# First batch of the attention in three rounds of query blocks, with three pairs of tiles prepared ahead and six turns of 16 units

## The edit

The first sequence goes in three rounds: query block 0 (four heads a visit, 32 units), block 1 (two heads a visit, 64 units), blocks 2 and 3 as before. Three pairs are prepared ahead in place of five. The two short rounds are cut in six turns of 16 units (TINY), two and four, each with one pair, so that the first MID turn prepares the same pair as before. A visit of four heads loads q and k with twelve transfers that each hold all four heads. Where a round has one query block, `mix_nodes` sums the blocks of two heads together. (A further kind of turn, BROAD, has tables but is not used.)

```diff
+    FIRST_PHASES = [(0,), (1,), (2, 3)]
     PHASES = [(0, 1), (2, 3)]
-    LEAD = 5
-    N_SHORT, N_MID = 4, 7
+    LEAD = 3
+    TINY, SHORT, MID, BROAD, WIDE = range(5)
+    TURNS = [(2, TINY), (4, TINY), (7, MID)] + [(1, WIDE), (7, MID)] * 3
+    HOSTS = (MID, BROAD, WIDE)
+    ABS_ON_ACT = LEAD + 6
...
-        for phase in PHASES:
+        for phase in (PHASES if b else FIRST_PHASES):
...
-        count, kind = (N_SHORT, SHORT) if r == 0 else (N_MID, MID) if r % 2 else (1, WIDE)
+        count, kind = TURNS[r]
...
-    STORE_AT = (16, 23, 53)
+    STORE_AT = (11, 16, 23, 34, 53)
...
+                    span = slice(heads[0], heads[0] + n)
+                    for at, m, first in Q_ROWS:
+                        for a in range(m):
+                            sp.dma_start(qT[q][(at + a) * HD:(at + a + 1) * HD, 0:n * nq * P].rearrange("d (h s) -> d h s", h=n),
+                                         q_parts[span, :, first + a, t0 * P:(t0 + nq) * P].rearrange("h d s -> d h s")
                                          ).then_inc(qk_loaded[q], 16)
...
-                            if new < LEAD + N_SHORT:
+                            if new < ABS_ON_ACT:
...
+                TINY_AT = (2, 4, None, 5, 6, 7, 9, 10, 13, 14, 11)
                 SHORT_AT = (3, 6, None, 8, 9, 11, 13, 15, 19, 20, 17)
...
+                    weights = recip[:, :].unsqueeze(2).to_broadcast([P, 2 * CH, HD])
+                    if len(phase) == 2:
+                        dve.tensor_tensor(outputs_of(i)[:, (c - 1) * CH:(c + 1) * CH, :], summed[:, :, 0:HD], weights,
+                                          ALU.mult).then_inc(s["o_ready"], 2)
+                        return
+                    both = vo[:, :, :].rearrange("p (b t) (h d) -> p b h t d", b=B, h=H)[:, i // H, i % H - 1:i % H + 1, c * CH:(c + 1) * CH, :]
+                    dve.tensor_tensor(both, summed[:, :, 0:HD].rearrange("p (e t) d -> p e t d", e=2),
+                                      weights.rearrange("p (e t) d -> p e t d", e=2), ALU.mult).then_inc(s["o_ready"], 2)
...
+                PRODUCTS_AT = ({12: (1, 3), 13: (0, 2)}, {18: (1, 3), 20: (0, 2)}, {28: (0,), 29: (1,), 30: (2,), 31: (3,)},
+                               {42: (0,), 43: (1,), 44: (2,), 45: (3,)}, {70: (0,), 74: (1,), 78: (2,), 82: (3,)})
+                SUMS_AT = ({14: 0, 15: 2}, {21: 0, 22: 2}, {29: 0, 30: 1, 31: 2}, {43: 0, 44: 1, 45: 2, 46: 3},
+                           {72: 0, 76: 1, 80: 2, 84: 3})
...
                 SHORT_AT = (1, 4, None, None, 8, 9, 11, 13, 15, 17)
+                TINY_AT = (1, 3, None, None, 5, 6, 8, 9, 10, 11)
```

More of the change, by code:

```diff
@@ L874, in build_attention @@
     TP = T // G
+    FIRST_PHASES = [(0,), (1,), (2, 3)]
     PHASES = [(0, 1), (2, 3)]
-    LEAD = 5
-    SHORT, MID, WIDE = 0, 1, 2
-    N_SHORT, N_MID = 4, 7
+    LEAD = 3
[3 more added lines that the diff above has]
+    ABS_ON_ACT = LEAD + 6
     TAIL = TP - 4
@@ L943, in columns, with merged, loads_until, vals_until @@
         return first[2], last[2] + (CH - last[1]) * P
+    def merged(v):
+        return len(visits[v][0]) > 2
+    def loads_until(v):
+        return sum(12 if merged(w) else 6 * len(visits[w][0]) for w in range(v % 2, v + 1, 2)) * 16
     late_of = {u: n for n, u in enumerate(u for u in range(U) if units[u][3] is not None)}
-    def vals_until(stint):
-        return sum(1 + shape_of(v)[3] // CH for v, e, i in stints[:stint])
+    def vals_until(visit):
+        return sum(len(visits[v][0]) * (1 + shape_of(v)[3] // CH) for v in range(visit))
     NP = max(len(p) for p in pieces)
@@ L964, in build_attention @@
         done = max(u for u in end_of if block_of[u] < blocks_until(post))
-        m = max(free, min(n for n, (start, size, kind) in enumerate(turns) if start > done))
+        m = min(n for n, (start, size, kind) in enumerate(turns) if start > done and n >= free and kind in HOSTS)
         posts[m], free = post, m + 1
-    assert len(posts) == TAIL and max(posts) < len(turns)
+    assert len(TURNS) == len(rounds) - 1 and len(posts) == TAIL and max(posts) < len(turns)
     def new_of(m):
         return LEAD + m if LEAD + m < TP else None
-    STORE_AT = (16, 23, 53)
+    STORE_AT = (11, 16, 23, 34, 53)
     def store_unit(pair):
@@ L1053, in build_attention @@
         NE_BUF = 5
-        BURST = (range(17, 22), (0, *range(24, 32)), range(64, 73))
+        BURST = (range(11, 15), range(17, 22), (0, *range(24, 32)), range(37, 46), range(64, 73))
         ew = [sb(f"ew{n}", [P, 1024]) for n in range(NE_BUF)]
@@ L1150, in load_heads @@
                     sp.wait_ge(s["part_stored"], pairs_for(v) * 64)
[L1151 to L1154, removed]
+                    if not merged(v):
+                        for e, i in enumerate(heads):
+                            for at, m, first in Q_ROWS:
+                                sp.dma_start(qT[q][at * HD:(at + m) * HD, e * nq * P:(e + 1) * nq * P],
+                                             q_parts[i, :, first:first + m, t0 * P:(t0 + nq) * P].rearrange("d a s -> a d s")
+                                             ).then_inc(qk_loaded[q], 16)
+                            for at, m, first in K_ROWS:
+                                sp.dma_start(kT[q][at * HD:(at + m) * HD, e * nk * P:(e + 1) * nk * P],
+                                             k_parts[i, :, first, 0:nk * P].unsqueeze(0).to_broadcast([m, HD, nk * P])
+                                             ).then_inc(qk_loaded[q], 16)
+                        return
+                    span = slice(heads[0], heads[0] + n)
+                    for at, m, first in Q_ROWS:
+                        for a in range(m):
+                            sp.dma_start(qT[q][(at + a) * HD:(at + a + 1) * HD, 0:n * nq * P].rearrange("d (h s) -> d h s", h=n),
+                                         q_parts[span, :, first + a, t0 * P:(t0 + nq) * P].rearrange("h d s -> d h s")
                                          ).then_inc(qk_loaded[q], 16)
-                        for at, m, first in K_ROWS:
-                            sp.dma_start(kT[q][at * HD:(at + m) * HD, e * nk * P:(e + 1) * nk * P],
-                                         k_parts[i, :, first, 0:nk * P].unsqueeze(0).to_broadcast([m, HD, nk * P])
+                    for at, m, first in K_ROWS:
+                        for a in range(m):
+                            sp.dma_start(kT[q][(at + a) * HD:(at + a + 1) * HD, 0:n * nk * P].rearrange("d (h s) -> d h s", h=n),
+                                         k_parts[span, :, first, 0:nk * P].rearrange("h d s -> d h s")
                                          ).then_inc(qk_loaded[q], 16)
@@ L1275, in weigh_values @@
                     tiles = slice(part * CH, part * CH + CH)
-                    pool.wait_ge(s["val_ready"], vals_until(visit_stint[v]) + heads)
+                    pool.wait_ge(s["val_ready"], vals_until(v) + heads)
                     vv = values_of(i)[:, t0:t0 + CH, :]
@@ L1280, in weigh_values, with parts_of @@
                                        ALU.mult).then_inc(s["val_ready"], 1)
+                def parts_of(v):
+                    return len(visits[v][0]) * shape_of(v)[3] // CH
                 def weigh_visit(v):
                     weigh_nodes(v)
-                    for part in range(CH):
+                    for part in range(parts_of(v)):
                         weigh_values(v, part)
@@ L1306, in unit @@
                     v = visit_of[u] + 1
-                    part_at = (2, 3, 8, 9) if len(visits[v - 1][0]) == 2 else (2, 3, 7, 9)
-                    if 1 < v < V and u - first_unit[v - 1] in part_at:
+                    part_at = {(0,): (2, 3, 4, 5), (1,): (2, 3, 4, 5), (2,): (1, 2, 3, 4), (3,): (2, 3, 4, 5),
+                               (0, 1): (2, 3, 8, 9), (2, 3): (2, 3, 7, 9)}[visits[v - 1][1]]
+                    if 1 < v < V and u - first_unit[v - 1] in part_at[:parts_of(v)]:
                         part = part_at.index(u - first_unit[v - 1])
@@ L1312, in unit @@
                         weigh_values(v, part)
-                    if at == (10, 13, 28)[kind] and new is not None:
+                    if at == (6, 10, 13, 19, 28)[kind] and new is not None:
                         add_up(new)
@@ L1433, in lead @@
                         step()
+                TINY_AT = (2, 4, None, 5, 6, 7, 9, 10, 13, 14, 11)
                 SHORT_AT = (3, 6, None, 8, 9, 11, 13, 15, 19, 20, 17)
                 MID_AT = (4, 6, 10, 9, 15, 17, 19, 22, 26, 28, 23)
+                BROAD_AT = (6, 9, 15, 14, 23, 26, 28, 33, 39, 42, 35)
                 WIDE_AT = (6, 12, 18, 17, 22, 38, 44, 52, 66, 68, 55)
@@ L1444, in unit @@
                 def unit(u, at, kind, new, fin, post):
-                    where = (SHORT_AT, MID_AT, WIDE_AT)[kind]
+                    where = (TINY_AT, SHORT_AT, MID_AT, BROAD_AT, WIDE_AT)[kind]
                     if at in where and not (new == LEAD and where.index(at) in AHEAD):
@@ L1539, in angles @@
```

(35 more changed lines are left out.)

## The computation

```python
x = x + 0.5 * ffn(layernorm(x))
x = x + attention(layernorm(x))
x = x + 0.5 * ffn(layernorm(x))

def attention(x):
    q, k, v = (heads of x @ Wq, x @ Wk, x @ Wv)
    node_probs = softmax(heads of x @ Wr)                       # 4 nodes per head
    expected_pos = cumsum(node_probs, axis=2) - node_probs      # over the tokens
    cos, sin = interpolated tables at expected_pos
    cos_w, sin_w = sums over the nodes of node_probs * cos, node_probs * sin
    q_r, k_r = q and k rotated by cos_w, sin_w
    scores = q_r @ k_r.T * SCALE + log(node_probs @ node_probs.T + 1e-08)
    scores = where(causal, scores, -inf)
    return (softmax(scores) @ v) @ Wo
```

## Where the time went without the edit

| what | value |
|---|---|
| time, median of 3 runs | 2760.69 us (2758.44 to 2762.41) |
| the profiled execution's own span | 2768.9 us |
| TensorE matmul busy over the span | 2421.5 us (87%) |
| ScalarE busy | 1709.3 us (62%) |
| VectorE busy | 1628.3 us (59%) |
| GpSimd busy | 931.8 us (34%) |

### Profiler output for the unedited kernel

How to read it: one execution, slowest core, us unless ns; L and a number is a source line. 1 busy time by engine, 2 the same in 40 slices (tenths; PEclk the granted TensorE clock), 3 DMA queues, 4 the chain that set the end, 5 groups by cost and what they waited for, 6 DMA issues and landing times. The chain is left out here.

```text
span 2768.9 us, 102913 instructions
## 1 busy us (share of the span) xinstructions
PE 2421.5 (87%) x45278; PEld 1874.3 (68%) x45278; DVE 1628.3 (59%) x3404; ACT 1709.3 (62%) x2183; POOL 931.8 (34%) x1507
## 2 busy tenths in 40 slices
PE   7288655788999999999999999999999999973886
PEld 4255422566787878887787888778788888742554
DVE  7733189788776776666766656767742111177431
ACT  6222134657778787778778777877777777662221
POOL 1178701223222224422222442222243222111787
PEclk9599966899999999999999999999999999985998
DMA  7545411211212112212112221211121111162554
GB/s 243 170 94 104 72 43 31 71 54 56 63 58 63 48 58 64 71 56 67 55 56 66 71 64 59 64 59 58 59 77 58 49 44 50 53 233 55 102 104 72
DMA packets 185103, 207.18 MB, mean 75 GB/s; under 512 B 35984, under 2 KB 151712, under 8 KB 184480
## 3 DMA queue, kind: packets, MB, share of 16 engines
q1 hardware_dynamic: 158880, 165.60, 19.3%
q0 software_dynamic: 24576, 34.10, 7.6%
q10 hardware_dynamic: 1152, 0.26, 0.0%
HBM read 131.68 MB, written 76.02 MB: 75 GB/s over the span
## 5 line engine op out<-in xcount | busy, mean ns | idle before, releaser
L1820 PEld LDWEIGHTS at_mix<-at_val,at_ew 128*64 128x64 f32 x34816 | 1211.4, 137 | 191.5 <-issue 19.0
L1335 ACT ACTIVATE at_ew<-at_ring 128x1024 f32<-128x1024 f32 (+1 forms) x1280 | 1125.3, 898 | 325.7 <-PE at_ring L1802 318.4
L1820 PE MATMUL at_mix<-at_val,at_ew 128*64 128x68 f32 x34816 | 1248.5, 223 | 1.2 <-DVE at_mixed L1624 0.6
L1802 PE MATMUL at_ring<-at_qT,at_kT 98*64 98x512 bf16 (+3 forms) x5120 | 693.4, 351 | 28.5 <-ACT at_ew L1335 19.3
L1256 POOL TENSOR_SCALAR_AFFINE_SELECT at_ew<-at_ew 128x256 f32<-128x256 f32 x512 | 249.8, 490 | 1021.7 <-ACT at_ew L1335 1019.8
L1624 DVE TENSOR_TENSOR at_mixed<-at_mix,at_prob 128x272 f32<-128x272 f32 x256 | 112.3, 439 | 479.9 <-PE at_mix L1820 478.3
L1802 PEld LDWEIGHTS at_ring<-at_qT,at_kT 98*64 98x64 bf16 x5120 | 223.9, 111 | 87.0 <-ACT at_ew L1335 34.9
L1278 POOL TENSOR_TENSOR at_val<-at_vo,at_val 128x256 f32<-128x256 f32 x384 | 274.7, 736 | 7.5
L356 POOL DMA_INDIRECT out_dram<-ffn_xn,ffn_idx_all x128 | 208.4, 1628 | 53.3 <-issue 35.6
L1885 PE MATMUL at_side<-at_w_all,at_turned 128*64 128x512 f32 (+1 forms) x1024 | 203.5, 543 | 20.4 <-ACT at_turned L1351 16.3
L346 POOL DMA_INDIRECT ffn_xn<-table,ffn_idx_all x128 | 125.1, 977 | 270.6 <-DMA ffn_idx_all<-ffn_idx_hi 232.2
(11 more groups left out here) (249 smaller groups left out, 2706.2 us busy)
## 6 DMA issues: line engine op xcount, KB each, us to landing
table<-ffn_xn SPq DMA_DIRECT2D x32, 512.0 KB, 6.6
q_parts<-at_parts SPq DMA_DIRECT2D x64, 192.0 KB, 2.6
k_parts<-at_parts SPq DMA_DIRECT2D x64, 192.0 KB, 2.9
at_qT<-q_parts SPq DMA_DIRECT2D x128, 96.0 KB
at_kT<-k_parts SPq DMA_DIRECT2D x64, 192.0 KB
ffn_front<-in_L_attn_x_dram SPq DMA_DIRECT2D x16, 512.0 KB, 5.7
ffn_w_in<-in_L_ffn_w_dram SPq DMA_DIRECT2D x32, 256.0 KB
at_xin<-out_dram SPq DMA_DIRECT2D x32, 256.0 KB, 6.5
```

The source lines that it names most:

```text
L1335: act.activation(ew[u % NE_BUF][:, a:b], ring[u % 2][:, a:b], ACT.Exp).then_inc(s["exp_ready"], 1)
L1802: lastm = pe.matmul(ring[u % 2][h:h + HALF, at:at + (CH - t) * P], kT[q][:, kc + j * P + h:kc + j * P + h + HALF], qT[q][:, qc + t * P:qc ...
L1820: m = pe.matmul(mix[block_of[u] % 2][h:h + HALF, t * K * VW:(t + 1) * K * VW], ew[u % NE_BUF][:, col + h:col + h + HALF], val[q][:, tile0 ...
```

## On the chip

The kernel now needs 0.95% more time.

The kernel became slower: 2787.24 us (median of 4 runs, 2785.66 to 2791.64) against 2761.55 us before (here the median of 4 runs), a ratio of 1.0095 with a 95% interval of 1.0082 to 1.0107, some 26 us.

The account below looks back on a forecast made before the run. VectorE was taken as the fuller engine in the short turns: 49 us more there against 62 us less ahead gives 13 us, of which the new boundary leaves 8 us. Forecast 2752 us, 8 times in 10 between 2736 and 2772 us.

Parts of the forecast that it names:

- Two pairs less ahead save about 62 us: Stretch before all units: two of five pairs leave it, removing 2 x 154/5, about 62 us of pure path.
- VectorE's work in the first two rounds becomes about 199 us, TensorE's about 177 us: Short turns: six pairs bring VectorE to 142 + 57 us and add some 2 x 12 us to TensorE.
- VectorE would be 0.86 full, so the turns take 231 us: Short turns: fullness taken between 0.93 (214 us) and 0.78 (255 us), making them 49 us longer.
- The new boundary costs 5 us: New round boundary: store and twelve load transfers take about 12 us, of which short units hide only some 7 us.
- The strongest way to the other side: Short turns: waits per unit persist, VectorE 0.78 full, turns 255 us, kernel about 2776 us; slower overall was given 0.23.
- The rival that the new rounds themselves are dear: Follow-up forecast, first rounds: extra rounds cost; 2780 us or more with six pairs ahead and three turns; no chance given.
- That a turn has one fixed cost: Follow-up theory, short turns: one pair's chain sets some 44 to 50 us however few units; no chance given.
- VectorE's work does count: Follow-up rival, short turns: VectorE's work sets them, so leaving out 20.6 us of sums gives 2766 to 2769 us.

## Looking back

### Why the prediction was wrong

In this kernel the attention goes in units; a pair is two tiles of tokens whose q and k are prepared, either ahead of all units or in a turn, a stretch of units between which the steps of one pair are set.

The cause of the 26 us: **the work of a pair in a turn is a chain of handoffs through one PSUM tile, from TensorE to ScalarE to VectorE and back, which keeps a turn of 16 units at 42 to 51 us, where one of 24 takes 47 to 48 us. The change made six such turns where there were four.** It gained 57.5 us ahead and lost 84.1 us in the turns, 42 us for each of the two pairs. When two of the handoffs of a pair were left out of the short turns, 9.1 us of TensorE's work, the kernel took 2761.69 us against 2787.24 us. ScalarE had idled ahead of these two for 26.0 us in the six turns, and for 7.3 us in the four turns of the kernel before.

Step by step:

- *Two pairs less ahead save about 62 us.* It was 57.5 us between the same two instructions. The mechanism was right, the term slightly large, because the 154 us also held the head start of one pair more.
- *VectorE's work in the first two rounds becomes about 199 us, TensorE's about 177 us.* VectorE had 201.8 us. TensorE was busy for 190.9 us, 38 us more than before where 24 us were added; its granted clock fell from 0.93 to 0.85 of full speed there.
- *VectorE would be 0.86 full, so the turns take 231 us.* This is the step that failed. Nobody was fuller than before: VectorE 0.76, TensorE 0.72, and the turns took 265 us. The prediction took the idle time of the old turns (22% of VectorE) for room that moved work could fill. Much of it was time in which an engine waited for the next link of a pair's chain, and a new pair brings its own waits with it: in the six short turns VectorE waited 28 us for a pair's steps on TensorE, besides 24 us for the weighted sums. The trace before said so in part: a turn of 24 units took about 45 us with 38 us of work on TensorE and 35 us on VectorE, so neither was full.
- *The new boundary costs 5 us.* TensorE waited 6.8 us for loads there, and 4.2 us at the old boundary behind it, where it had waited 0.4 us; this second wait was not in the prediction. The two are at most 10.6 us of the 84.1 us; without the handoffs they stayed (12.1 us) and the time fell by 25.5 us. What they cost by themselves was not measured.
- *The strongest way to the other side: the steps of a pair wait for one another as often per unit as now, VectorE stays 0.78 full, 2776 us.* This is nearly what happened, with a further turn to it: the waits go more by pairs than by units. On query block 1, 16 units with a pair took 44 us and 32 units with a pair 50 us. With the units unchanged, six turns of 16 made this stretch 121 us longer than three of 32 units, 40 us for each further pair in the turns; a pair prepared ahead of all units took 29 us.

The rival that the new rounds themselves are dear (a block that ends every second unit, loads of four heads) fell: the same rounds with six pairs ahead and three turns of 32 units took 2755.94 us, 0.9982 (0.9972 to 0.9991) of the kernel before. With five pairs ahead and two turns of 16 and two of 32 units they took 2769.06 us. That a turn has one fixed cost fell too: with four pairs ahead, one turn of 32 units and four of 16, 2783.81 us came out where a fixed cost gave 2767 us, as the stretch where the long turn meets the short ones took 55.9 us for 20 units; why is open. And VectorE's work does count: without 20.6 us of sums the kernel took 2773.02 us, about 14 us less, so the chain lies on VectorE for much of a turn. The clock is not needed for the 25.5 us, as it was 0.87 without the two handoffs and 0.85 with them. What stays open is how much of the loss is the order of the tables: TensorE's and ScalarE's halves of a handoff stand one unit apart in a turn of 16, two in one of 24 and three in one of 32. No run changed this distance, or the clock, alone.

The Trainium skill, in "Perfetto Trace Analysis", section "Identifying the Most-Contended Engine", names the engine with the highest occupancy as the one to improve first. By occupancy that is VectorE in a short turn (34.46 of 44 us); the runs here give a part of that, as 20.6 us less of its work brought about 14 us, while 9.1 us less of TensorE's, with its handoffs, brought 25.5 us. The Trainium skill says on the same page, in section "Optimizing Scalar/DVE Operations", that where ScalarE or VectorE are not saturated but cause bubbles on other engines, breaking up their instructions may let work be done sooner. This trace has that condition: ScalarE was busy for 26 of 44 us in a short turn, and over the six turns TensorE waited 55.5 us for its exponentials. No run here broke up an instruction.

### What to carry to other kernels

Idle time in a software-pipelined loop is room for moved work only if the work can fill it without waits of its own; before a serial stretch is moved into such a loop, measure what one more item costs there (here about 40 us of turn, against 29 us ahead). An iteration whose length is set by a chain over several engines gets cheaper per unit when it is longer: three turns of 32 units took 2755.94 us here and six of 16 took 2787.24 us, though three pairs more were prepared ahead. Where no engine is full, look for the handoffs at which two engines stand in turn, and price one by leaving it out.

### What the runs showed of the hardware that was not expected

TensorE's granted clock differed with how the turns are cut, for the same units: over the turns of the first two rounds it was 0.85 with turns of 16 units and 0.97 with turns of 32, where it was 1.00 in the second turn. The weighted matmuls show what that is worth. Their group on TensorE between 500 and 550 us of the kernel after, where the granted clock was 0.73, and then between 800 and 850 us, in a stretch that ran at 1.00:

```profile
L1861 PE MATMUL at_mix<-at_val,at_ew 128*64 128x68 f32 x342 | 17.2, 265 | 0.0
...
L1861 PE MATMUL at_mix<-at_val,at_ew 128*64 128x68 f32 x882 | 31.5, 223 | 0.0
```

The mean of one rose from 223 to 265 ns. The clock has two levels, 1.2 and 2.4 GHz, so 0.73 is a mix of both. In the stretch at 0.73 TensorE waited 8.2 us for ScalarE's exponentials and 6.8 us for a load; in the one at 1.00 it was busy throughout, 50.0 of 50 us.
